# A four-layer graph network: edges counted by two digits on TensorE, records filled by ScalarE, the first norm moved into the ranking, two additions of layer 1 moved ahead of a wait

## The edit

- Counting: the block number is split into a high digit (16 values) and a low one (8). VectorE makes one-hot rows of both, TensorE multiplies them for seven columns at once and sums over all; VectorE keeps the products that belong to the same column and a last matmul adds them up. The ranking pass stays as it was.
- Records: ScalarE copies key, node and address; GpSimd only scatters.
- Loads: the keys have semaphores of their own; the fill of `slots_dst` is cut into 15 DMAs between attribute loads; the first two attribute loads of the second key are issued early, and the layer's outer weights late.
- The first norm runs after four chunks of the first ranking, and ScalarE issues the store of table 0.
- Layer 1: the additions `add(n - 2, at, 0)` and `add(n - 2, at, 1)` stand ahead of the wait for the weights.

```diff
 SCATTERED = [PAIRS * CHUNK * 16, (CHUNKS - PAIRS) * CHUNK * 16]
 EARLY, LATE_TURNS = 2, 3
+HIGH, LOW, SEVEN = 16, 8, 7
+PART = SEVEN * 14
+PARTS = COLS // PART
...
         pairs_b = area.take(NTILES * NTILES).rearrange("p (a b) -> p a b", b=NTILES)
+        high_f, low_f = area.take(COLS), area.take(COLS)
+        digits = square[:, 0:3 * PART * (HIGH + LOW) // 2].bitcast(BF16).rearrange("p (s n) -> p s n", s=3)
+        is_high = digits[:, :, 0:PART * HIGH]
+        is_low = digits[:, :, PART * HIGH:]
+        same_column = area.take(SEVEN)
+        same_digit = area.take(HIGH)
+        by_low = area.take(4 * SEVEN * LOW)
+        by_digit = area.take(4 * LOW)
+        by_block = area.take(4 * HIGH * LOW)
         in_b = area.take(2 * 4 * BUCKETS).bitcast(BF16).rearrange("p (s q b) -> p s q b", s=4, q=4)
         seen = sb("seen", 1)
...
         def _(sp):
-            sp.dma_start(key[0], a["src"]).then_inc(loaded, 16)
-            sp.dma_start(key[1], a["dst"]).then_inc(loaded, 16)
+            sp.dma_start(key[0], a["src"]).then_inc(keys_loaded[0], 16)
+            sp.wait_ge(fill_ready, 1)
+            sp.dma_start(slots_src.rearrange("(p k n) r -> p k (n r)", p=P, n=FILL),
+                         repeat(fill_s.rearrange("p (o c) -> p o c", o=1), 1, ROW // FILL)).then_inc(filled_src, 16)
             sp.dma_start(x[0:NT, :].rearrange("p (b f) -> p b f", f=F),
                          a["x"].rearrange("(b p) f -> p b f", p=NT)).then_inc(loaded, 16)
+            sp.dma_start(key[1], a["dst"]).then_inc(keys_loaded[1], 16)
             sp.dma_start(scale_a[0:NT, :], a["node_vec1"]).then_inc(loaded, 16)
-            sp.wait_ge(fill_ready, 2)
-            sp.dma_start(slots_src.rearrange("(p k n) r -> p k (n r)", p=P, n=FILL),
-                         repeat(fill_s.rearrange("p (o c) -> p o c", o=1), 1, ROW // FILL)).then_inc(filled_dram, 16)
-            sp.dma_start(slots_dst.rearrange("(p k n) r -> p k (n r)", p=P, n=FILL),
...
                         sp.wait_ge(chunk_scattered[s], i * (CHUNK * 16))
                     load_attributes(0, s, i * 2 + s)
-            turns(sp, PAIRS, chunk)
+            def fill_dst(i):
+                sp.dma_start(slots_dst.rearrange("(p k n) r -> p k (n r)", p=P, n=FILL)[:, bass.ds(i, 1), :],
+                             fill.rearrange("p (o c) -> p o c", o=1)).then_inc(filled_dst, 16)
+            chunk(0, True, False)
+            for s in range(2):
+                load_attributes(1, s, s, late_loaded)
+            sp.wait_ge(fill_ready, 2)
+            with sp.Fori(1, ROW // FILL + 1) as i:
+                chunk(i, False, False)
+                fill_dst(i - 1)
+            with sp.Fori(ROW // FILL + 1, PAIRS - 1) as i:
+                chunk(i, False, False)
+            chunk(PAIRS - 1, False, True)
+            sp.wait_ge(filled_dst, 16 * (ROW // FILL))
+            load_outer(0)
             for s in range(2):
                 sp.wait_ge(chunk_scattered[s], SCATTERED[s])
-            sp.wait_ge(normed, 1)
-            sp.dma_start(table[0].rearrange("(b p) f -> p b f", p=NT),
-                         h[0:NT, :].rearrange("p (b f) -> p b f", f=F)).then_inc(table_written, 16)
...
                     for c in range(SLOTS):
                         more(i, c)
                         if c < 2:
-                            sp.wait_ge(chunk_scattered[c], i * (CHUNK * 16) + (SCATTERED[c] + CHUNK * 16))
+                            sp.wait_ge(late_scattered[c], i * (CHUNK * 16) + CHUNK * 16)
                             load_attributes(1, c, i * 2 + (2 + c), late_loaded)
...
-                    pool.tensor_copy(stage[:, s, :, 0].bitcast(I32).rearrange("p (q c) -> p q c", q=4), chunk_cols(key[1 - k], c))
-                    pool.tensor_copy(stage[:, s, :, 1].rearrange("p (q c) -> p q c", q=4), chunk_cols(loc[k], c))
-                    pool.tensor_copy(to[:, s, :].bitcast(I32).rearrange("p (q c) -> p q c", q=4), chunk_cols(addr[k], c)).then_inc(chunk_filled[s], 1)
-                done = late_filled if filled else chunk_filled
+                done = (chunk_filled, late_filled)[k]
                 pool.wait_ge(done[s], 1)
                 pool.sem_clear(done[s])
                 for j in range(CHUNK):
                     pool.indirect_dma_start(out=slots, out_offset=bass.IndirectOffsetOnAxis(ap=to[:, s, j:j + 1], axis=0),
-                                            in_=stage[:, s, j, :], in_offset=None).then_inc(chunk_scattered[s], 16)
-            pool.wait_ge(filled_dram, 32)
+                                            in_=stage[:, s, j, :], in_offset=None).then_inc((chunk_scattered, late_scattered)[k][s], 16)
+            pool.wait_ge(filled_src, 16)
             def first_records(i, first, last):
                 for s in range(1 if last else 2):
-                    scatter_chunk(0, s, i * 2 + s, True)
+                    scatter_chunk(0, s)
             turns(pool, PAIRS, first_records)
-            pool.wait_ge(addr_ready, 2 * CHUNKS)
+            pool.wait_ge(filled_dst, 16 * (ROW // FILL))
             for c in range(EARLY):
-                scatter_chunk(1, c, c, False)
+                scatter_chunk(1, c)
             for layer in range(4):
                 rec = rec_s if layer % 2 == 0 else rec_d
                 pool.wait_ge(table_written, TABLES[layer])
...
+            def fill_chunk(k, s, c, found=None):
+                stage, to = ((stage_s, to_s), (stage_d, to_d))[k]
+                done = (chunk_loaded, late_loaded)[k]
+                act.wait_ge(done[s], 16)
+                act.sem_clear(done[s])
+                if found is not None:
+                    act.wait_ge(addr_ready, found)
+                copy(stage[:, s, :, 0].bitcast(I32).rearrange("p (q c) -> p q c", q=4), chunk_cols(key[1 - k], c))
+                copy(stage[:, s, :, 1].rearrange("p (q c) -> p q c", q=4), chunk_cols(loc[k], c))
+                copy(to[:, s, :].bitcast(I32).rearrange("p (q c) -> p q c", q=4), chunk_cols(addr[k], c)
+                     ).then_inc((chunk_filled, late_filled)[k][s], 1)
+            def first_records(i, last):
+                for s in range(1 if last else 2):
+                    fill_chunk(0, s, i * 2 + s, i * 2 + (s + 1))
+            act.wait_ge(keys_loaded[1], 16)
+            for i in range(2):
+                first_records(i, False)
             act.wait_ge(centred, 1)
             activation(square[0:NT, :], h[0:NT, :], ACT.Square).then_inc(squared, 1)
             act.wait_ge(var_ready, 1)
             activation(var[0:NT, :], var[0:NT, :], ACT.Sqrt).then_inc(root_ready, 1)
+            first_records(2, False)
             act.wait_ge(normed, 1)
+            act.dma_start(table[0].rearrange("(b p) f -> p b f", p=NT),
+                          h[0:NT, :].rearrange("p (b f) -> p b f", f=F)).then_inc(table_written, 16)
+            with act.Fori(3, PAIRS - 1) as i:
+                first_records(i, False)
+            first_records(PAIRS - 1, True)
+            for c in range(EARLY):
+                fill_chunk(1, c, c, CHUNKS + c + 1)
+            scale_outer(0)
+            act.wait_ge(addr_ready, 2 * CHUNKS)
             for layer in range(4):
                 kinds, wide = KINDS[layer], WIDE[layer]
                 high = kinds * wide
...
@@ -902,16 +951,18 @@
             mm, tr = nc.tensor.matmul, nc.tensor.transpose
             pe.wait_ge(consts_ready, 7)
             for k in range(2):
-                base = 2 * k * QUADS
-                def count(i, first, last):
-                    for s in range(4):
-                        pe.wait_ge(in_ready, i * 4 + (base + s + 1))
-                        mm(bank(0, 0, 4 * BUCKETS), ones_b[:, :], in_b[:, s].rearrange("p q b -> p (q b)"),
-                           start=(first and s == 0), stop=(last and s == 3), skip_group_check=True).then_inc(in_used, 1)
-                turns(pe, QUADS // 4, count)
+                base = k * QUADS
+                for c in range(PARTS):
+                    pe.wait_ge(digits_ready, k * PARTS + c + 1)
+                    o = bank(0, c * 4 // PARTS * SEVEN * LOW, (c * 4 // PARTS + 1) * SEVEN * LOW, SEVEN * HIGH)
+                    for j in range(PART // SEVEN):
+                        last = mm(o, is_high[:, c % 3, j * SEVEN * HIGH:(j + 1) * SEVEN * HIGH],
+                                  is_low[:, c % 3, j * SEVEN * LOW:(j + 1) * SEVEN * LOW],
+                                  start=(c == 0 and j == 0), stop=(c == PARTS - 1 and j == PART // SEVEN - 1), skip_group_check=True)
+                    last.then_inc(digits_used, 1)
...
             step = Steps(dve, v_step)
             tt, ts, stt = nc.vector.tensor_tensor, nc.vector.tensor_scalar, nc.vector.scalar_tensor_tensor
             cp, reduce, memset = nc.vector.tensor_copy, nc.vector.tensor_reduce, nc.vector.memset
-            f3 = fill.rearrange("p (n r) -> p n r", r=REC_D)
+            step(memset(fill_s, 0.0))
             step(memset(small[:, :], 0.0))
```

(117 more changed lines are left out.)

46 lines of the change are left out of this document (13 added, 33 removed).

## What the kernel has to compute

```python
edge_index = jnp.stack([src, dst])
h = jnp.maximum(_layernorm(x, axis=-1), 0.0)
x = x + _L0_gnn_ref(h, edge_index, edge_attr_4, ...)      # sums at src, gathers at dst
h = jnp.maximum(_layernorm(x, axis=-1), 0.0)
x = x + _L1_gnn_ref(h, node_vec1, src, dst, edge_attr_4, edge_attr_64, ...)   # sums at dst
h = jnp.maximum(_layernorm(x, axis=-1), 0.0)
x = x + _L2_gnn_ref(h, edge_index, edge_attr_4, ...)
h = jnp.maximum(_layernorm(x, axis=-1), 0.0)
x = x + _L3_gnn_ref(h, edge_attr_4, ..., edge_index)

# in each layer, with its own products for m:
    m = ...(node_features[col], edge_attr)
    agg = jax.ops.segment_sum(m, row, num_segments=n)
```

## Where the time went without the edit

| | us |
|---|---|
| time, median of 3 runs (7807.46 to 7818.14) | 7809.93 |
| profiled execution: its own time / its span | 7821.4 / 7819.7 |
| busy: PE, DVE, POOL, ACT | 4905.9, 4915.6, 5203.9, 1038.5 |
| 4000 to 4400 us, in layer 1: busy PE, DVE, POOL; granted clock | 352.26, 282.65, 250.76; 0.98 |
| 2000 to 2400 us, in layer 0: busy PE, DVE, POOL; granted clock | 224.51, 207.59, 300.11; 0.65 |
| POOL idle ahead of its first copy for slots_dst, until attributes landed | 23.97 |
| scale_a load on SyncE's queue, issue | 17.01 |

### One profiled run, no edit

One profiled execution on the slowest core, in us unless ns is written; L12 is line 12 of the kernel. 1 busy time (PEld: TensorE's weight loads), 2 busy tenths in 40 slices (PEclk: granted clock), 3 DMA queues, 4 the chain that ended last, 5 costly groups with the idle time before them and its releaser, 6 DMA issues.

```text
span 7819.7 us, 100562 instructions
## 1 busy us (share of the span) xinstructions
PE 4905.9 (63%) x26618; PEld 3106.7 (40%) x26618; DVE 4915.6 (63%) x10772; ACT 1038.5 (13%) x3160; POOL 5203.9 (67%) x5438
## 2 busy tenths in 40 slices
PE   6447440155455555566888888857777766666665
PEld 1001000134344434444555555545555554454444
DVE  8999993145455545566677777658888886444443
ACT  0000000001011111111333333211111111011100
POOL 0778777677777777766566666466666664777775
PEclk9999999966666666677899999868787886556655
DMA  6000000222222222233233333632222224333336
GB/s 207 4 4 2 4 4 3 65 62 62 60 64 62 62 59 65 62 56 62 72 78 79 76 81 76 61 64 56 55 55 56 56 55 51 93 94 94 93 95 62
DMA packets 522657, 483.23 MB, mean 62 GB/s; under 512 B 350752, under 2 KB 429918, under 8 KB 520670
## 3 DMA queue, kind: packets, MB, share of 16 engines
q0 software_dynamic: 225280, 329.68, 21.0%
q1 hardware_dynamic: 284310, 144.74, 7.6%
q10 hardware_dynamic: 13000, 8.00, 0.3%
HBM read 405.94 MB, written 76.11 MB: 62 GB/s over the span
## 4 chain that ended last, share of the span: by engine, by line
DMA 29%; POOL 18%; PE 18%; issue 17%; DVE 16%; DVEq 2%; SPq 1%; ACT 0%; POOLq 0%; another core or an unknown queue 0%; ACTq 0%
DMA common<-slots_src 12%; POOL slots_src L587 8%; POOL common L618 7%; DMA late<-slots_dst 6%; DVE sums L1332 5%; DVE late L1403 4%; DMA common<-table,common 4%; DMA common<-table,late 3%; PE psum L965 3%; PE psum L964 3%; DMA late<-in_attrs 3%; PE psum L1130 3%; POOL slots_dst L587 2%; PE psum L1119 2%; DVE late L1397 2%
## 5 line engine op out<-in xcount | busy, mean ns | idle before, releaser
L971 PE MATMUL psum<-common 128*125 128x160 f32 (+1 forms) x5472 | 1444.8, 426 | 2059.0 <-DVE sums L1332 1762.3
L618 POOL DMA_INDIRECT common<-table,common x1824 | 1783.4, 978 | 907.8 <-issue 476.9
L618 POOL DMA_INDIRECT common<-table,late x1824 | 1742.0, 955 | 959.0 <-issue 491.3
L971 PEld LDWEIGHTS psum<-common 128*125 128x125 f32 (+1 forms) x5472 | 1175.8, 264 | 2391.1 <-DVE sums L1332 1862.5
L1332 DVE TENSOR_TENSOR sums<-sums,psum 125x160 f32 (+2 forms) x3648 | 1163.3, 319 | 339.9 <-PE psum L971 30.5
L587 POOL DMA_INDIRECT slots_src<-late x784 | 880.0, 1122 | 275.2 <-issue 230.9
L587 POOL DMA_INDIRECT slots_dst<-late x784 | 754.8, 963 | 243.1 <-issue 206.4
L1349 DVE TENSOR_TENSOR common<-common,iota_row 128x100 f32<-128x100 f32 x456 | 120.3, 264 | 1152.5 <-DMA common<-table,common 1143.4
L1349 DVE TENSOR_TENSOR late<-late,iota_row 128x128 f32<-128x128 f32 (+1 forms) x456 | 126.9, 278 | 670.6 <-DMA common<-table,late 660.6
L936 PE MATMUL psum<-sums,upto_b 128*128 128x504 bf16 x392 | 235.6, 601 | 493.4 <-DVE sums L1257 493.4
L1193 DVE TENSOR_TENSOR sums<-sums,iota_row 128x504 bf16<-128x504 f32 x784 | 497.5, 690 | 0.2
(11 more groups left out here) (223 smaller groups left out, 7694.5 us busy)
## 6 DMA issues: line engine op xcount, KB each, us to landing
late<-slots_dst SPq DMA_DIRECT2D x152, 420.0 KB, 3.4
slots_dst<-late SPq DMA_DIRECT2D x1, 32025.0 KB, 92.5
common<-table,common POOLq DMA_INDIRECT x1824
common<-table,late POOLq DMA_INDIRECT x1824
late<-in_attrs SPq DMA_DIRECT2D x49, 544.0 KB, 5.1
slots_src<-late POOLq DMA_INDIRECT x784
slots_dst<-late POOLq DMA_INDIRECT x784
common<-slots_src SPq DMA_DIRECT2D x152, 36.0 KB, 1.9
```

What stands on the lines that cost most here:

```text
L618: pool.indirect_dma_start(out=rows_x[:, s, t, :], out_offset=None, in_=table[layer], in_offset=bass.IndirectOffsetOnAxis(ap=rec[:, third, ...
L971: last = mm(o[0:high, :], hot[:, s, t, 0:high], rows_x[:, s, t, :], start=opens, stop=True, skip_group_check=True)
```

## A guess before measuring

The prediction took the kernel before layer 0's first gathers as bound by VectorE, then GpSimd, and layer 1 by TensorE. 7810 - 265 (sort) - 135 (layer 1) = 7410 us, range 7340 to 7500.

## Timing with the edit

Run time went down by 4.5%.

The changed kernel takes 7463.6 us (median of 4 runs, 7438.92 to 7470.56) where the kernel before takes 7812.25 (7807.46 to 7818.14): ratio 0.9553, 95% interval 0.9527 to 0.9579, 349 us less.

The account below looks back on a forecast made before the run.

Parts of the forecast that it names:

- The sort: forecast 265 us: Before layer 0's first gathers: savings in counting, copies, second count and attribute loads, less the norm, sum to about 265 us.
- An earlier first scatter: Start of the sort: two-digit counting and keys not waiting for small loads bring the first scatter near 78 us, 100 earlier.
- Copies taken off GpSimd: Sort, between chunks of scatters: ScalarE's copies take about 90 us off GpSimd (49 x 1.9).
- A shorter second count holding up GpSimd: Sort, counting of the second key: it blocks GpSimd for some 25 us only, giving 60 us back.
- The norm inside the ranking: Sort, ranking: placing the norm there gives up about 10 us of the 60 won from the second count.
- The attributes of the second key loaded early: Sort: the two attribute loads before the records no longer hold GpSimd, 24 us.
- Layer 1: forecast 135 us: TensorE stood 165 us before scatter matmuls for VectorE's additions; two of four now run while VectorE would wait, 135 back.
- the gathers, four of 1.22 us a group on GpSimd: Layer 1: four gathers cost 4.9 us a group, close below the new period, and will take some of the 135 us.
- the forecast's rival: Layer 1: TensorE granted 0.65 stretches some 1180 us of matmuls by half, ending near 8000 us; slower by over 0.2%: 0.02.

## Review

### Why the prediction was right, and where it missed

**The main cause.** Layer 0 starts gathering 269.4 us earlier (1171.5 in place of 1440.9 us), because the row of 784 scatters on GpSimd begins 104.6 us earlier (74.4, 179.0), takes 137.4 us less (1055.4, 1192.8), and is followed sooner by the first gather (41.7 us, 69.1). The other 86 us come from layer 1 (1336.5 in place of 1422.4), where two of the four additions of a group stand ahead of VectorE's wait for the weights and TensorE waits 106 us less for them. Layer 0 did not change, and from the end of layer 1 on the traces differ by 4 us. The whole was forecast at 7410 us and came to 7463.6, mainly because layer 1 gave 49 us less than forecast.

**The sort: forecast 265 us, measured 269.** The frame was right: GpSimd is the limit once it has addresses. That the sum came within 4 us is in part luck, as the copies were put 24 us too high and the second count 13 too low. Term by term:

- An earlier first scatter, forecast 100 us: 104.6. With the first key alone counted the old way the first scatter came 88 us later, the first gather 103 us later and the kernel took 7542.9 in place of 7463.6 us. The other 16 us of the 104.6 are the keys that no longer wait for the small loads (VectorE began on them at 7.9 in place of 24.2 us).
- Copies taken off GpSimd, forecast 90 us: with them put back alone the first gather came 66 us later (7508.8 us), 1.35 us a chunk. The forecast's 1.9 us was read from 300 to 500 us, where they cost most (1.8 a chunk from 200 to 500 us, 1.4 from 700 to 1000), and it added up the durations of the check and the three copies, which overlap: mostly they start 0.13 to 0.14 us apart and take 0.2 us each.
- A shorter second count holding up GpSimd, forecast 60 us: near in size, wrong in form. The forecast read 26 scatters in 120 us as a pace. With the second key alone counted the old way scatters took 1.48 us each and the first gather came only 23.5 us later (7468.1 us). The rest was one scatter that hung for 71.6 us. With the old second count and the copies on GpSimd put back together a scatter hung for 93.6 us, and the first gather came 156 us later, 67 more than the two costs apart (7589.9 us). Whether the hang needs the copies is not shown: both scatters that hung came behind one of GpSimd's pauses of 2 us, these pauses come once in 112 scatters in every kernel, and with the old second count alone none fell in the count. The copies may do no more than move a pause into it. In a run of the old sort in which the scatter behind that pause passed, the first gather came at 1391.4 and not 1440.9 us, so the hang is worth 49.5 us there. 23.5 + 49.5 = 73 us for this term.
- The norm inside the ranking, forecast as a loss of 10 us: two scatters took 5.11 and 6.31 us beside its two-input instructions, in place of 0.96, 9.5 us. It was not put back in a run.
- The attributes of the second key loaded early, forecast 24 us: GpSimd went from its last scatter of the first key to its first of the second in 1.3 us, 26.2 before, so 24.9. These five come to 104.6 + 66 + 73 - 9.5 + 24.9 = 259 us; the other 10 of the 269 are not assigned.

**Layer 1: forecast 135 us, measured 86.** This is the step that missed. Its mechanism holds, its size does not. TensorE stood 165 us before its scatter matmuls, waiting for additions on VectorE, and the forecast took 135 of them back for moving two of a group's four additions ahead of the wait for the weights. In the kernel before, these waits ended with the second of the two additions that were moved. TensorE's whole wait there fell from 170.5 to 64.1 us: 106, not 135. Of the 106, 12 came back as a wait of the weight matmuls for ScalarE's activation (1.2 to 12.8 us), and 8 as slower matmuls (PE busy 1255.3, then 1262.8 us): 106 - 12 - 8 = 86.

What is left of the wait, 60.6 us in 70 pieces, still ends with the second moved addition. In its new place it stands ahead of the wait for the weights, but behind VectorE's one-hot rows of the next group, and these wait until GpSimd's gathered rows have landed. One such place, with the one-hot rows in `L1429` and `L1432`, two additions in `L1412` and the scatter matmul in `L1013`:

```profile
3848.98 0.29 DVE L1429 TENSOR_TENSOR late<-late,iota_row 128x128 f32<-128x128 f32 x1 [1.38 <-DMA common<-table,late]
3849.30 0.69 DVE L1432 TENSOR_TENSOR common<-late 128x512 f32<-128x512 f32 x1
3849.92 0.77 DVE L1412 TENSOR_TENSOR sums<-sums,psum 128x160 f32 x2
3850.74 0.38 PE L1013 MATMUL psum<-late,common 128*96 128x64 f32 x2 [1.30 <-DVE sums L1412]
```

Some 27 us lie behind such a wait for gathered rows and some 26 behind the node work that VectorE does once in a block, mostly 1.41 us at a time. The forecast named the gathers, four of 1.22 us a group on GpSimd, as what would take the rest, and in part they do: VectorE waited 62.1 us for them in layer 1, 27.7 before. But GpSimd is not full there: 213.1 us of its idle time ended only when VectorE freed a slot for the next rows. Additions placed ahead of the one-hot rows as well were not run.

**The clock.** With the additions ahead of the wait TensorE is fuller and yet is granted less: 0.95 in the middle 1000 us at 951 us busy, against 0.98 and 1.00 at 883 and 881 us busy with the additions behind it. Of the first 120 stretches of 10 us of layer 1, 23 lay under 0.9 in the changed kernel, 14 in the kernel before and 3 in the kernel with the additions put back. It comes back in every profile: in all seven kernels with the additions ahead, one profile each, 19 to 23 of the 120 lay under 0.9, and layer 1 took 1315.9 to 1336.5 us; in the two with them behind it took 1388.3 and 1422.4. Where the clock fell has a pattern in part: seven of the eight falls in layer 1 of the kernel before came 5 us after the matmuls of a block's node work began, and 6 of the 19 in the changed kernel within 6 us of them.

The kernel with the additions put back took 7515.4 us, 52 more than the changed one and not 86: 107 - 12 of waits, less 42 us of slower matmuls (1262.8 against 1220.4 us). So the additions are worth 52 us against the fastest layer 1 seen without them and 86 against that of the kernel before. In the kernel before with the additions alone, layer 1 took 1329 us, so the old sort is not what cost it. Why the kernel with the additions put back kept the full clock all but throughout, and why the fuller ones lose it in spells, stays open: no run tells. The clock was the forecast's rival, at 0.65 for all of layer 1 and near 8000 us; it came in spells and cost tens of microseconds.

**The hold-up.** VectorE's count with both inputs in SBUF stretched the scatters from 0.96 to 1.48 us; the same count with the block numbers read from PSUM left them at 0.96 us, and that kernel, old second count and all, took 7432.6 us, 31 less than the changed one. Only 10.5 us of that lie in the sort; 13.6 are in layer 1, which the edit does not touch and which took 1316 to 1336 us in the other kernels with the additions ahead. The Trainium skill, SBUF — State Buffer, section Who interferes with whom, says that a VectorE instruction with two SBUF inputs contends with a GpSimd instruction that reads SBUF, and one with a single SBUF input, outside its two-port modes, does not. The two counts agree with that. The same page says that the loser is fully blocked until the first finishes; the hang of 71.6 us, over some 120 VectorE instructions of 0.59 us, goes beyond one instruction, and here the measurement decides.

### What to carry to other kernels

Where GpSimd issues indirect DMAs back to back, look at the shape of every long run of VectorE instructions beside it, and at the longest single DMA issue and not the mean: one input moved to PSUM freed GpSimd wholly, at no cost to VectorE. Undo the parts of a change one by one and then in pairs, as two parts here were worth 67 us more together than apart. Where a wait shrinks less than expected, find the instruction that ends what is left of it, and what that one stands behind. Where the limiting engine is TensorE, a wait taken away is not all gained: count what the next wait and the granted clock take.

### What the runs showed of the hardware that was not expected

- A single indirect DMA issue on GpSimd can hang for 71.6 or 93.6 us under an unbroken row of two-input VectorE instructions, until that row ends. Both times it was the scatter behind a pause of 2.0 us, and in one execution of the same sort the scatter in that place (at 670.35 us) took 0.97 us.
- GpSimd's row of scatters has a pause of 1.4 to 2.2 us in place of 0.30 once in 112 scatters, in every kernel, with and without copies between the chunks. What makes it is not known.
- TensorE was granted 0.50 in the new ranking (100 to 545 us) and 1.00 in the old one. Its ranking matmuls took the same 601 ns on average in both, and VectorE ranked a chunk of the first key in 9.1 us, 9.2 before.
- TensorE's clock fell to its lower level in spells in the fullest part of the kernel: 20 us from 3720 in the changed kernel were granted 0.61 with TensorE busy for all 20.00 us, after 20 us at 1.00 and 19.12 busy. The node matmuls of a block had begun at 3719.39.

```profile
3700.00:3720.00 20.00, 19.12 (x213) 12.54 (x213) 16.90 (x53) 6.95 (x25) 15.31 (x16) 1.00 0.40 101
3720.00:3740.00 20.00, 20.00 (x122) 11.56 (x122) 9.51 (x33) 3.07 (x9) 9.54 (x11) 0.61 0.20 47
```
